# One gathered tile in 98 fetched row by row from another queue, in a three-layer graph stage

## The edit

The last tile of each group (number 97, "pulled") is no longer gathered by GpSimd. SyncE fetches its 128 rows, one transfer of 1 KB each, into a fiftieth buffer: it loads the row's number into a register and issues a transfer from that row of `table_y`. The rows are spread over the 88 tiles that SyncE counts from tile 6 to tile 93 of the group, one or two after each. Before tile 6 is counted, SyncE waits until all pairs of the group before have been summed, and at tile 97 it waits for all 128 row transfers in place of a gather. In layer 0, SyncE also copies the column of row numbers into one partition at the start of each group. The sort writes the number of the fiftieth buffer for that tile, by one more VectorE instruction. To make room, `bias` has one row block and not two. The core of the diff:

```diff
+PULLED = TILES - 1
+PULL_FROM, PULL_TILES = 6, 88
...
+        order.then(v.scalar_tensor_tensor(out=slot, in0=tile, scalar=float(PULLED), in1=slot, op0=ALU.is_ge, op1=ALU.add))
...
-        got, hot = sb("got", [SLOT, RING, D]), sb("hot", [SLOT, HOTS * QUAD, P])
-        w_self, bias = sb("w_self", [128, 2, D]), sb("bias", [P, 2, D])
+        got, hot = sb("got", [SLOT, RING + 1, D]), sb("hot", [SLOT, HOTS * QUAD, P])
+        w_self, bias = sb("w_self", [128, 2, D]), sb("bias", [P, D])
+        laid, pulls = c.sem(n_("laid"), n_("pulls"))
...
+                def pull(g, rows):
+                    _, values = nc.values_load_multi_w_load_instructions(
+                        slots.pulled[0:1, g, rows.start:rows.stop], engines=[mybir.EngineType.SP], min_val=0, max_val=2 * N - 1,
+                        skip_runtime_bounds_check_because="each is the number of a row of the table, or zero")
+                    for i, value in zip(rows, values):
+                        sp.dma_start(got[i:i + 1, RING, :], table_y[bass.ds(value, 1), :]).then_inc(pulls, 16)
                 for t in range(GROUPS * TILES):
+                    g, tile = divmod(t, TILES)
...
-                    sp.wait_ge(gathered[t % RING], 16 * (layer * ROUNDS + t // RING + 1))
+                    if tile == 0 and first:
+                        if g:
+                            sp.wait_ge(sort.placed, g)
+                        sp.dma_start(slots.pulled[0:1, g, :], slots.row[:, g * TILES + PULLED:g * TILES + PULLED + 1]).then_inc(laid, 16)
+                    if tile == PULL_FROM:
+                        if first:
+                            sp.wait_ge(laid, 16 * (g + 1))
+                        wait_from(sp, summed, PAIRS * g)
+                    if tile == PULLED:
+                        sp.wait_ge(pulls, 16 * SLOT * (g + 1))
+                    else:
+                        sp.wait_ge(gathered[t % RING], 16 * (tiles_before(t, t % RING) + 1))
                     sp.sem_inc(arrived, 1)
+                    rows = range(*(SLOT * min(max(i, 0), PULL_TILES) // PULL_TILES for i in (tile - PULL_FROM, tile - PULL_FROM + 1)))
+                    if rows:
+                        pull(g, rows)
...
             @block.gpsimd
             def _(pool):
                 for t in range(GROUPS * TILES):
+                    if t % TILES == PULLED:
+                        continue
```

More of the change, by code:

```diff
@@ L221, in __init__ @@
         self.dst = c.sb(scope, "slot_dst", [SLOT, GROUPS * PAIRS])
-        self.pair = c.sb(scope, "slot_pair", [1, GROUPS * PAIRS, 2], I32)
+        self.tables = c.sb(scope, "slot_tables", [2, GROUPS * PAIRS * 2], I32)
+        self.pair = self.tables[0:1, :].rearrange("o (p k) -> o p k", k=2)
+        self.pulled = self.tables[1:2, 0:GROUPS * SLOT].rearrange("o (g r) -> o g r", g=GROUPS)
         self.need = c.sb(scope, "slot_need", [1, GROUPS * QUADS, 2], I32)
@@ L828, in gather_stage, with tiles_before @@
         sum_banks = c.psum[0:P, 0:SUMS, 0:D]
+        def tiles_before(t, slot):
+            turns, tiles = (ROUNDS // 2, t // TILES) if slot == PULLED % RING else (ROUNDS, t // RING)
+            return layer * turns + tiles
         def pairs_before(step):
@@ L844, in _ @@
                 sp.dma_start(w_self[:, :, :], A["L0_gnn_loop_w"][layer].rearrange("(k p) n -> p k n", k=2)).then_inc(landed, 16)
-                for i, n in enumerate(("L0_gnn_bias", "L0_gnn_ln_beta")):
-                    sp.dma_start(bias[:, i, :], row_bcast(A[n][layer], P)).then_inc(landed, 16)
+                sp.dma_start(bias[:, :], row_bcast(A["L0_gnn_bias"][layer], P)).then_inc(landed, 16)
+                sp.dma_start(selfp[:, 0, :], row_bcast(A["L0_gnn_ln_beta"][layer], P)).then_inc(landed, 16)
+                def pull(g, rows):
[4 more added lines that the diff above has]
+                        sp.dma_start(got[i:i + 1, RING, :], table_y[bass.ds(value, 1), :]).then_inc(pulls, 16)
                 for t in range(GROUPS * TILES):
+                    g, tile = divmod(t, TILES)
                     if messages and t == (GROUPS - 1) * TILES:
@@ L880, in sum_up @@
                     _, values = nc.values_load_multi_w_load_instructions(
-                        slots.pair[0:1, pairs[0]:pairs[0] + n, :].rearrange("o p k -> o (p k)"), engines=[mybir.EngineType.PE], min_val=0, max_val=RING - 1,
+                        slots.pair[0:1, pairs[0]:pairs[0] + n, :].rearrange("o p k -> o (p k)"), engines=[mybir.EngineType.PE], min_val=0, max_val=RING,
                         skip_runtime_bounds_check_because="each is a remainder of a pair's number, whatever the counts are")
@@ L971, in keep @@
                     dve.wait_ge(own_ready, t + 1)
-                    v.tensor_tensor(selfp[:, t, :], bias[:, 0, :], c.banks[SUMS][0:P, 0:D], ALU.add).then_inc(kept, 1)
+                    v.tensor_tensor(selfp[:, t, :], bias[:, :], c.banks[SUMS][0:P, 0:D], ALU.add).then_inc(kept, 1)
                 def keep_blend(t):
@@ L979, in _ @@
                 dve.wait_ge(landed, 48)
-                v.tensor_tensor(bias[:, 0, :], bias[:, 0, :], bias[:, 1, :], ALU.add).then_inc(bias_s, 1)
+                v.tensor_tensor(bias[:, :], bias[:, :], selfp[:, 0, :], ALU.add).then_inc(bias_s, 1)
                 dve.wait_ge(bias_s, 1)
```

## The program it belongs to

```python
for l in range(N_LAYERS):            # 3
    xs = h[src]                      # 50000 rows of 256
    m = jnp.where(is_r0, xs @ W[l, 0], xs @ W[l, 1])
    agg = jax.ops.segment_sum(m, dst, num_segments=n)
    hn = _layer_norm(agg, ln_gamma[l], ln_beta[l]) + bias[l] + h @ loop_w[l]
    h = relu(hn) if l < N_LAYERS - 1 else hn
```

## Where the time went without the edit

| what | before |
|---|---|
| median of 3 executions | 2623.6 us (2622.68 to 2624.1) |
| profiled execution: its own time | 2623.04 us |
| profiled execution: span | 2621.2 us |
| busy share PE / DVE / ACT / POOL | 69% / 44% / 24% / 55% |
| first and last gather issue of GpSimd | 109.2 us, 1731.1 us |
| gather, from issue to landing | 2.6 / 2.8 / 5.9 us (min / median / max) |

### Profiler output for the unedited kernel

How to read it: one execution, slowest core, us unless ns; L and a number is a source line. 1 busy time by engine, 2 the same in 40 slices (tenths; PEclk the granted TensorE clock), 3 DMA queues, 4 the chain that set the end, 5 groups by cost and what they waited for, 6 DMA issues and landing times. The chain is left out here.

```text
span 2621.2 us, 31689 instructions
## 1 busy us (share of the span) xinstructions
PE 1798.2 (69%) x7178; PEld 1244.4 (47%) x7178; DVE 1145.1 (44%) x2483; ACT 624.4 (24%) x1458; POOL 1430.5 (55%) x1505
## 2 busy tenths in 40 slices
PE   4777767777766666567666656535978986359992
PEld 2455544554444444443444444423556763346661
DVE  8687878535311111124111111157924447742223
ACT  2311111111211111113111111123412443424440
POOL 0277777772377777770777777752512353214441
PEclk9999999999888888999898998977969998569996
DMA  4333333332433333333333333320000150201125
GB/s 115 99 103 103 102 103 101 115 105 72 123 105 105 106 105 105 115 106 109 107 106 105 105 106 105 105 61 25 0 18 6 31 173 25 97 23 63 63 65 161
DMA packets 112717, 232.25 MB, mean 89 GB/s; under 512 B 32683, under 2 KB 64245, under 8 KB 112331
## 3 DMA queue, kind: packets, MB, share of 16 engines
q0 software_dynamic: 64544, 175.49, 23.3%
q1 hardware_dynamic: 47273, 51.94, 6.7%
q10 hardware_dynamic: 770, 3.20, 0.3%
HBM read 194.29 MB, written 36.24 MB: 88 GB/s over the span
## 5 line engine op out<-in xcount | busy, mean ns | idle before, releaser
L865 POOL DMA_INDIRECT ga_got<-table_y,slot_row x1176 | 1125.7, 957 | 594.1 <-issue 251.9
L890 PE MATMUL bank<-ga_got,ga_hot 128*125 x2928 | 822.5, 430 | 492.6 <-SPq L853 460.5
L890 PEld LDWEIGHTS bank<-ga_got,ga_hot 128*125 128x125 f32 x2928 | 581.2, 209 | 722.2 <-issue 636.0
L967 DVE TENSOR_TENSOR ga_hot<-bank,slot_dst 128x500 f32<-128x500 f32 (+1 forms) x372 | 248.3, 670 | 924.2 <-PE bank L890 891.7
L946 ACT ACTIVATE aggr<-bank 125x256 f32<-125x256 f32 x300 | 115.2, 384 | 1238.7 <-PE bank L890 1238.7
L2092 POOL DMA_INDIRECT table_ys<-ex_y,ex_dest x56 | 55.4, 990 | 120.4 <-DVE ex_y L2172 120.4
L2114 PE MATMUL bank<-ex_w,ex_xT 128*128 x224 | 109.1, 611 | 3.2 <-ACT ex_xT L2144 3.2
L2131 PE MATMUL bank<-ex_w,ex_hT 128*128 x448 | 106.7, 381 | 1.7 <-ACT ex_hT L2154 0.8
L2087 POOL DMA_INDIRECT ex_xs<-table_h,ex_token x56 | 54.4, 972 | 81.7 <-SPq L2081 64.9
L937 ACT ACTIVATE bank<-aggr 125x256 f32<-125x256 f32 x225 | 87.2, 388 | 7.1
L2131 PEld LDWEIGHTS bank<-ex_w,ex_hT 128*128 128x128 f32 x448 | 80.8, 190 | 12.3 <-issue 3.5
(11 more groups left out here) (394 smaller groups left out, 2679.7 us busy)
## 6 DMA issues: line engine op xcount, KB each, us to landing
ga_got<-table_y,slot_row POOLq DMA_INDIRECT x1176, 2.8
ex_w<-in_L_ffn_W SPq DMA_DIRECT2D x16, 512.0 KB
table_y<-fr_y SPq DMA_DIRECT2D x25, 224.0 KB
table_y<-so_area SPq DMA_DIRECT2D x25, 224.0 KB
table_y<-me_area SPq DMA_DIRECT2D x25, 224.0 KB
ex_got<-table_ys SPq DMA_DIRECT2D x10, 560.0 KB
X<-in_x POOLq DMA_DIRECT2D x5, 625.0 KB, 9.9
table_x<-ata_xt SPq DMA_DIRECT2D x25, 113.8 KB
```

Of the source, the lines that this page charges most:

```text
L865: nc.gpsimd.indirect_dma_start(got[:, t % RING, :], None, table_y, bass.IndirectOffsetOnAxis(ap=slots.row[:, t:t + 1], axis=0)).then_inc(g ...
L890: nc.tensor.matmul(sum_banks[:, bass.ds(bank, 1), :].rearrange("p o d -> p (o d)"), hot[:, QUAD * (step % HOTS) + i, :], got[:, bass.ds(sl ...
L967: v.tensor_tensor(hot[:, s:s + n, :], c.kept_f[:, 0:P].unsqueeze(1).to_broadcast(wide), slots.dst[:, pairs[0]:pairs[0] + n].unsqueeze(2).t ...
```

## Timing with the edit

Change in run time: -0.19%.

The changed kernel took 2619.49 us (median of 18 executions, 2616.84 to 2624.81) against 2624.35 us for the kernel before (18 executions, 2622.17 to 2628.94): a ratio of 0.9981, 95% interval 0.9974 to 0.9988. That is 4.9 us, where about 14 had been forecast. The profiled execution of the changed kernel took 2622.63 us, in the upper part of its range, with a span of 2620.8 us against 2621.2 before. So the trace shows less of the gain than the medians do. What it does show is where the rest went: not into the dense stages, for behind the last sum both traces have 886 us left (2621.2 - 1734.9 and 2620.8 - 1734.7).

What follows compares the result with a forecast made beforehand. Gathers, at GpSimd's issue pace, were taken to bound the graph layers: 12 issues fewer x 1.25 = 15.0 us, less about 1 us for layer 0 and the sort instruction, gave 14 us gained, 2609.5 us, range 2605 to 2640 us.

Steps and rivals of the forecast that it cites:

- within 0.2% of the kernel before: Whole kernel: one of three outcomes, given chance 0.1, beside faster by over 0.2% (0.68) and slower by over 0.2% (0.22).
- What bounds the stage: Graph layers: gathers bound them; TensorE waits on SyncE's count of arrived tiles, which come as GpSimd issues them, 1.25 us apart.
- SyncE's price of a row: SyncE's queue: 0.39 us plus 0.2 us for the number's load, 0.59 us a row; 1.45 rows make 0.86 us per tile.
- The load of the number: SyncE, each row: loading the row's number, whose duration no profile row showed, was allowed 0.2 us.
- The transfers with their register work: SyncE, each row: 0.321 us to issue plus 0.037 and 0.029 us of register work, 0.39 us a row.
- The claim that counts would not be late at a group's end: End of each group: counts late by under a microsecond elsewhere, but not here, since the last four tiles carry no rows.
- The strongest way to a slower kernel: SyncE: a row costing about 1.0 us makes a group last 135 us against 122.5, the kernel about 2774 us.
- The 0.07 us per count: SyncE, in the slower case: 98 counts per group at some 0.07 us each, added to 128 us of rows.
- The allowance of 1 us for layer 0: Layer 0: about 1 us taken off the gain for less slack beside VectorE's sort and for the added sort instruction.
- not 15: GpSimd in the graph layers: 12 of 1176 issues removed at 1.25 us each, 15.0 us off the path.

## Looking back

### Why the prediction was wrong

The forecast was 2609.5 us, 14 us faster; measured were 2619.49 us, 4.9 us faster. That lies inside the stated range and just within 0.2% of the kernel before, an outcome that had been given a chance of 0.1.

The main cause of the measured outcome is that the rows added to SyncE's queue (one load of row numbers per tile, one 1 KB transfer per row) take it longer than the gathers' pace allows, so that tiles which have landed are counted late. Three rows on two tiles took SyncE 2.58 us where GpSimd issues two tiles in 2.50 us. Over the last group of layer 1 that made 112.7 us against 108.8 us; at its tile 93 the count came at least 4.4 us after the landing. With the same rows at the same tiles, but their numbers loaded eight at a time, the kernel took 2612.35 us against 2624.74 us before: loading per tile cost about 7.5 of the 12.4 us that the change can give.

The traces of these two kernels show where. From first gather to last sum, layers 1 and 2 took 494.2 and 492.9 us with one load per tile and 489.0 and 488.8 us with eight numbers per load, some 9 us apart in a profiled execution that lay 3.1 us above its median. About 6 of these lie between the last gather's issue and the last count (6.2 and 5.7 us against 2.8 and 2.9), about 3 between the last count and the last sum (4.1 and 3.4 us against 2.4 and 2.3), where TensorE still had products left over that had come in a bunch, after some 7 us at a granted clock of 0.50.

Point by point:

- What bounds the stage was right: TensorE waits for counts, and the gathers set the pace at 1.25 us a tile. With 4 issues fewer, GpSimd's part of layer 1 went from 490.1 to 483.9 us, where 5 us had been forecast.
- The step that failed is SyncE's price of a row, put at 0.59 us, or 0.86 us per tile, "below 1.25, so that counts come late by under a microsecond". It was 0.86 us per row, which makes 1.29 us per tile (the mean of a tile with one row and one with two). For these three rows the sum had 3 x 0.59 = 1.77 us, and 2.58 us were measured. The load of the number, for which no row stood, had been allowed 0.2 us a row; the two loads took 0.46 us (one number) and 0.63 us (two), 1.09 us in place of 0.60. The transfers with their register work, taken from rows that measured larger ones, took 0.96 us in place of 1.17. The remaining 0.5 us, the gaps between the instructions and the counts, were in no term. So two omissions of about equal size make the difference.
- The Trainium skill, "DMA: Bandwidth & Descriptors", section "Latency and other measured facts", gives a floor of about 600 ns for such a load. The trace differs in part: loads of one number took 0.431 us (median of 1056 in the run with one row per tile), below that floor; loads of eight took 0.687 us. With that page's figure the sum would have been an estimated 1.45 x 0.39 + 0.6 = 1.17 us per tile, which is close to the limit of 1.25 us.
- The claim that counts would not be late at a group's end, because the last four tiles carry no rows, did not hold. The last count of layer 1 came 6.2 us after the last gather's issue, not 2.8 us as before. The tile fetched by rows is itself the last of its group, and its last row is issued only behind tile 93: at ten of the twelve groups' ends SyncE waited for such a row to land, 9.8 us in all. The counts of the tiles ahead came in a bunch, TensorE had its last 20 products of the layer still to do, and its last sum began at 1180.8 us against 1181.3 us.
- The strongest way to a slower kernel had been put at a row of 1.0 us. The mechanism was the right one. The 0.07 us per count in that price stood in no row; the counting instruction took 0.017 us (median), the gaps beside it not included. The measured 0.86 us lies between the allowance and that price, where a group's rows last a little longer than the tiles they stand behind, and the ten tiles without rows between two groups' rows let SyncE catch up: in the eight groups of layers 1 and 2 the first row was issued 3.4 to 4.7 us after the gather of the tile that it stands behind, the last row 7.8 to 9.0 us after, and the next group began anew. So the delay was paid at the end of a layer and not in each group. Most of the gain was spent, and the kernel did not become slower.
- The allowance of 1 us for layer 0 was too small. In the profiled executions with eight numbers per load, from first gather to last sum, layers 1 and 2 became shorter by 5.0 and 5.1 us (494.0 to 489.0 us and 493.9 to 488.8 us), but layer 0 only by 1.7 us (516.7 to 515.0 us). There the last tile was counted at 605.5 us, not 612.3, but the last sum began at 623.7 us, not 625.9. At that place TensorE also does the products of the blend, as the lines of that kernel between 605.5 and 624 us show (work, count, busy us, mean ns, idle before):

```profile
L928 PE MATMUL bank<-ga_got,ga_hot 128*125 x28 | 7.1, 393 | 5.2 <-issue 5.2
L942 PE MATMUL bank<-mixer,HT 128*125 128x128 f32 x41 | 6.2, 282 | 0.3
L934 PE MATMUL bank<-ga_w_self,HT 128*125 128x256 f32 x4 | 1.0, 379 | 0.0
```

  That these products, interleaved with the last sums, hold layer 0's end is argued from these lines and was not tried by itself. The ceiling was measured: with the last tile filled by a single transfer, and SyncE free, the kernel took 2613.18 us, 11.6 us under the kernel before, and not 15.

The two profiled executions differ by only 0.4 us, the medians by 4.9 us, because the one with the change lay 3.1 us above its median and the one of the kernel before 1.3 us below. With the change it also had the lowest granted clock of the 18 executions (0.873; the others 0.874 to 0.886), so its trace may show the clock's part as larger than usual. What sets the spread of single executions stays open: 8.0 us with the change, but 6.8 us for the kernel before, whose SyncE had time to spare.

### What to carry to other kernels

Work moved onto an engine that "only waits and counts" is free only while its cost per step stays under the pace of what it counts; add up every instruction of the step, loads of register values and gaps included, and compare with the pace before anything else. A load into registers cost far less per value for many than for one (0.43 us for one, 0.69 us for eight here), so load several values at once, ahead of their use. Ask also whether the work is needed at all: 44 of the 128 rows fetched per group belonged to slots without an edge, and with 88 rows of one load each, and one transfer for the other 40, the kernel took 2611.12 us.

### What was not expected of the hardware

A load of two numbers into SyncE's registers took 0.631 us where one took 0.459 us, but eight took only 0.687 us. A transfer of one row of 1 KB occupied SyncE's queue for 0.254 us with an address from a register and for 0.215 us from a fixed row, against 0.321 us for the larger register-addressed transfers of the kernel before. And 1536 such small transfers beside GpSimd's gathers left the gathers' pace at 1.25 us and their median landing time at 2.8 us.
